# Scan stage: six PSUM banks as three rotating ones for inputs and three for states, and the vector engine's additions one scan later

### What does this kernel compute?

```python
x = h                                   # layernormed
xz = x @ in_proj_w; xi, z = jnp.split(xz, 2, axis=-1)
xc = silu(causal_conv4(xi) + conv_b)
dt_raw, Bs, Cs = split(xc @ x_proj_w)   # 1, 16, 16 columns
dt = softplus(dt_raw * dt_w + dt_b)
dA = jnp.exp(dt[..., None] * A)                         # [b, l, 512, 16]
dBx = dt[..., None] * Bs[:, :, None, :] * xc[..., None] # [b, l, 512, 16]
def step(h, inp):
    dA_t, dBx_t, C_t = inp
    h = jnp.clip(dA_t * h + dBx_t, -10000.0, 10000.0)
    y = jnp.einsum('bds,bs->bd', h, C_t)
    return (h, y)
_, ys = lax.scan(step, h0, xs)
y = (ys + xc * D) * silu(z)
h = h + y @ out_proj_w
```

### Which lines change?

Of eight PSUM banks, two stay with the side work. The other six were four for inputs (one for each `c`) and two for states (even and odd tiles); now inputs rotate through three and states through three. An input transpose waits for the scan three before it instead of four; a state transpose waits for the reader of the state three before it, which is of the other kind (even or odd). TensorE's order at a position was: a state transpose, the side work, at the last position of a group the first state transpose of that group, the input transpose four scans ahead. It is now: state transpose or transposes, input transpose three scans ahead, side work. VectorE's additions to `y` move from behind the first and third scan of the next group to behind the second and fourth. The clipping branch treats one `c` at a time.

```diff
@@ -495,7 +495,7 @@
         sem = lambda n: K["sem"]("s2_" + n)
         sb = lambda n, s, d=F32: ctx.enter_context(nc.sbuf_tensor("s2_" + n, s, d))
         h, ident, bank = K["h"], K["ident"], K["bank"]
-        DB, HB, X6, X7 = (0, 1, 2, 3), (4, 5), 6, 7
+        DB, HB, X6, X7 = 3, 3, 6, 7
         nm = Norm(ctx, nc, K, "s2n", (bank[X6], bank[X7]))
         w_in, w_x, w_dt, w_out = sb("w_in", [P, KD, 2 * INNER]), sb("w_x", [P, MI, 33]), sb("w_dt", [P, MI, P]), sb("w_out", [P, MI, D])
         par = sb("par", [P, 16 + 4 * MI])
@@ -525,6 +525,8 @@
             sem("w_pool"), sem("w_act"), sem("dA_ready"), sem("dBx_psum"), sem("hs_ready"), sem("hsT_psum"), sem("y_added"))
         part_ready, part_added = sem("part_ready"), sem("part_added")
         yT_psum, y2_ready, yg_ready, o_psum, h_ready = sem("yT_psum"), sem("y2_ready"), sem("yg_ready"), sem("o_psum"), sem("h_ready")
+        input_bank = lambda g, c: bank[(g * MI + c) % DB]
+        state_bank = lambda g, t: bank[DB + (g * TT + t) % HB]
         block = ctx.enter_context(nc.Block())
 
         @block.sync
@@ -595,20 +597,20 @@
                 if c == 0:
                     need(pe, w_pool, (g + 1) * 2)
                     need(pe, w_act, (g + 1) * 2)
-                need(pe, hs_ready, (g - 1) * MI + c + 1)
+                need(pe, hs_ready, g * MI + c - DB + 1)
                 for t in range(TT):
-                    mm = pe.transpose(bank[DB[c]][:, t * P:(t + 1) * P], w[:, g % 2, t, c * P:(c + 1) * P], ident[:, :])
+                    mm = pe.transpose(input_bank(g, c)[:, t * P:(t + 1) * P], w[:, g % 2, t, c * P:(c + 1) * P], ident[:, :])
                 mm.then_inc(dBx_psum, 1)
 
             def turn_state(g, t):
 
                 need(pe, hs_ready, (g + 1) * MI)
                 if t % 2 == 0:
+                    need(pe, part_ready, 2 * g + t // 2 - 1)
+                else:
                     need(pe, y_added, 2 * g + t // 2)
-                else:
-                    need(pe, part_ready, 2 * g + t // 2)
                 for c in range(MI):
-                    mm = pe.transpose(bank[HB[t % 2]][:, c * P:(c + 1) * P], hs[:, g % 2, c, t * P:(t + 1) * P], ident[:, :])
+                    mm = pe.transpose(state_bank(g, t)[:, c * P:(c + 1) * P], hs[:, g % 2, c, t * P:(t + 1) * P], ident[:, :])
                 mm.then_inc(hsT_psum, 1)
 
             def turn_y(n, c):
@@ -674,18 +676,19 @@
             for t in range(TT):
                 turn_dtx(0, t)
             turn_bounds(0)
-            for c in range(MI):
+            for c in range(DB):
                 turn_input(0, c)
             for b in range(B):
                 for q in range(S * MI):
                     g, k = b * S + q // MI, q % MI
                     if k < MI - 1 and g:
                         turn_state(g - 1, k + 1)
-                    beside(b, q)
                     if k == MI - 1:
                         turn_state(g, 0)
-                    if g + 1 < G:
-                        turn_input(g + 1, k)
+                    ahead = g * MI + k + DB
+                    if ahead < G * MI:
+                        turn_input(ahead // MI, ahead % MI)
+                    beside(b, q)
             for t in range(1, TT):
                 turn_state(G - 1, t)
             for c in range(MI):
@@ -751,7 +754,7 @@
                 else:
                     need(act, part_added, (b * (S - 1) + s - 2) * 2 + t // 2 + 1 if s > 1 else b * (S - 1) * 2)
                     to = part[:, t // 2, :]
-                act.activation(to, bank[HB[1]][:, :], ACT.Copy, scale=bc[:, b % 2, t, S + s:S + s + 1]).then_inc(part_ready, 1)
+                act.activation(to, state_bank(g, t)[:, :], ACT.Copy, scale=bc[:, b % 2, t, S + s:S + s + 1]).then_inc(part_ready, 1)
 
             def weigh(g, t):
                 b = g // S
@@ -880,30 +883,27 @@
                 need(dve, dA_ready, g * MI + c + 1)
                 need(dve, dBx_psum, g * MI + c + 1)
                 need(dve, hsT_psum, (g - 1) * TT)
-                dve.tensor_tensor_scan(hs[:, g % 2, c, :], dA[:, (g * MI + c) % AHEAD, :], bank[DB[c]][:, :], 0.0, ALU.mult, ALU.add).then_inc(hs_ready, 1)
-
-            def clipped_scans(g):
-
-                need(dve, dA_ready, (g + 1) * MI)
-                need(dve, dBx_psum, (g + 1) * MI)
+                dve.tensor_tensor_scan(hs[:, g % 2, c, :], dA[:, (g * MI + c) % AHEAD, :], input_bank(g, c)[:, :], 0.0, ALU.mult, ALU.add).then_inc(hs_ready, 1)
+
+            def clipped_scan(g, c):
+
+                need(dve, dA_ready, g * MI + c + 1)
+                need(dve, dBx_psum, g * MI + c + 1)
                 need(dve, hsT_psum, (g - 1) * TT)
-                for c in range(MI):
-                    dve.tensor_scalar(hs[:, g % 2, c, 0:1], bank[DB[c]][:, 0:1], -LIM, LIM, ALU.max, ALU.min)
+                dve.tensor_scalar(hs[:, g % 2, c, 0:1], input_bank(g, c)[:, 0:1], -LIM, LIM, ALU.max, ALU.min)
                 with dve.Fori(0, T - 1) as i:
                     dve.drain()
-                    for c in range(MI):
-                        dve.scalar_tensor_tensor(step_sum[:, c:c + 1], dA[:, (g * MI + c) % AHEAD, bass.ds(i + 1, 1)], hs[:, g % 2, c, bass.ds(i, 1)],
-                                                 bank[DB[c]][:, bass.ds(i + 1, 1)], ALU.mult, ALU.add)
+                    dve.scalar_tensor_tensor(step_sum[:, c:c + 1], dA[:, (g * MI + c) % AHEAD, bass.ds(i + 1, 1)], hs[:, g % 2, c, bass.ds(i, 1)],
+                                             input_bank(g, c)[:, bass.ds(i + 1, 1)], ALU.mult, ALU.add)
                     dve.drain()
-                    for c in range(MI):
-                        dve.tensor_scalar(hs[:, g % 2, c, bass.ds(i + 1, 1)], step_sum[:, c:c + 1], -LIM, LIM, ALU.max, ALU.min)
-                dve.drain().then_inc(hs_ready, MI)
+                    dve.tensor_scalar(hs[:, g % 2, c, bass.ds(i + 1, 1)], step_sum[:, c:c + 1], -LIM, LIM, ALU.max, ALU.min)
+                dve.drain().then_inc(hs_ready, 1)
 
             def add_y(g, t):
 
                 b, s = g // S, g % S
                 need(dve, hsT_psum, g * TT + t + 1)
-                factor, state = bc[:, b % 2, t, S + s:S + s + 1], bank[HB[0]][:, :]
+                factor, state = bc[:, b % 2, t, S + s:S + s + 1], state_bank(g, t)[:, :]
                 if s == 0:
                     need(dve, yT_psum, (b - 1) * MI)
                     dve.tensor_scalar(y[:, b % 2, t, :], state, factor, None, ALU.mult).then_inc(y_added, 1)
@@ -943,12 +943,9 @@
             def all_states(b, clipped):
                 for q in range(S * MI):
                     g, k = b * S + q // MI, q % MI
-                    if not clipped:
-                        scan(g, k)
-                    elif k == 0:
-                        clipped_scans(g)
-                    if g and k % 2 == 0:
-                        add_y(g - 1, k)
+                    (clipped_scan if clipped else scan)(g, k)
+                    if g and k % 2:
+                        add_y(g - 1, k - 1)
                     beside(b, q)
 
             nm.dve_stats(dve, 0)
```

### What does the profiler show before the change?

The page is one execution under the profiler, slowest core; times in us unless marked ns, Lnnn a source line. Parts: engine busy times, 40 slices in busy tenths (PEclk is TensorE's granted clock), DMA queues, the critical chain, the costliest instruction groups (busy, mean ns, idle before and its releaser), DMA issues. The chain is left out here.

```text
span 1989.8 us, 23062 instructions
## 1 busy us (share of the span) xinstructions
PE 1606.3 (81%) x7538; PEld 1127.0 (57%) x7538; DVE 1115.7 (56%) x1967; ACT 783.5 (39%) x1337; POOL 623.8 (31%) x562
## 2 busy tenths in 40 slices
PE   6999999995586787877766865768888719999997
PEld 4767676763465666656655521546656515566664
DVE  5788887874589888988974411444434331111111
ACT  4333433321688688697851310122112112222221
POOL 5222222221356656557761100000020322323232
PEclk9999999997699898998997977879999959999999
DMA  3001010001000000000007099029100193121211
GB/s 120 1 4 40 3 40 3 16 0 34 0 1 1 1 1 1 1 1 1 1 2 279 28 344 388 36 76 310 42 22 1 40 336 117 30 32 30 32 32 19
DMA packets 54799, 122.84 MB, mean 62 GB/s; under 512 B 8896, under 2 KB 41536, under 8 KB 46688
## 3 DMA queue, kind: packets, MB, share of 16 engines
q1 hardware_dynamic: 44896, 104.86, 15.3%
q0 software_dynamic: 9792, 16.60, 4.1%
HBM read 91.91 MB, written 29.53 MB: 61 GB/s over the span
## 5 line engine op out<-in xcount | busy, mean ns | idle before, releaser
L883 DVE TENSOR_TENSOR_SCAN s_hs<-s_dA,bank 128x512 f32<-128x512 f32 x256 | 299.9, 1202 | 3.9 <-PE bank L600 1.9
L611 PE MATMUL bank<-ident,s_hs 128*128 128x128 f32 x1024 | 170.8, 294 | 60.5 <-DVE s_hs L883 50.4
L600 PE MATMUL bank<-ident,s_w 128*128 128x128 f32 x1024 | 171.4, 295 | 47.4 <-DVE s_hs L883 34.1
L2155 PE MATMUL bank<-s_w,s_xT 128*128 x468 | 203.5, 571 | 1.7 <-DVE s_hh L2268 1.3
L1000 POOL TENSOR_TENSOR s_w<-s_dtxT,s_bc 128x512 f32<-128x512 f32 x128 | 133.0, 1041 | 164.7 <-PE bank L600 160.1
L742 ACT ACTIVATE s_dA<-s_dt,s_neg_a 128x512 f32<-128x512 f32 x256 | 174.3, 713 | 17.1 <-DVE s_hs L883 17.0
L611 PEld LDWEIGHTS bank<-ident,s_hs 128*128 128x128 f32 x1024 | 126.8, 150 | 83.9 <-DVE s_hs L883 65.1
L600 PEld LDWEIGHTS bank<-ident,s_w 128*128 128x128 f32 x1024 | 129.5, 152 | 78.1 <-DVE s_hs L883 41.1
L39 PE MATMUL bank<-xT,w_in_high 128*128 128x512 f32 x512 | 165.1, 399 | 2.0 <-DVE xT L294 2.0
L1009 POOL TENSOR_TENSOR s_y<-s_y,s_part 128x512 f32<-128x512 f32 x120 | 154.1, 1284 | 11.7 <-ACT s_part L754 11.7
L359 DVE SCALAR_TENSOR_TENSOR acc<-bank,taps,acc 128x511 f32<-128x511 f32 (+2 forms) x192 | 143.1, 746 | 24.9 <-ACT acc L248 20.4
(11 more groups left out here) (342 smaller groups left out, 2900.4 us busy)
## 6 DMA issues: line engine op xcount, KB each, us to landing
s_W<-in_s_W SPq DMA_DIRECT2D x32, 1024.0 KB, 19.5
expert_rows<-s_pad SPq DMA_DIRECT2D x8, 2193.0 KB, 22.2
s_Wg<-in_s_Wg SPq DMA_DIRECT2D x16, 1024.0 KB, 20.9
s_w<-in_s_w SPq DMA_DIRECT2D x8, 1408.0 KB, 14.0
s_w<-in_s_w SPq DMA_DIRECT2D x8, 640.0 KB, 15.4
w_in<-in_W_inT SPq DMA_DIRECT2D x4, 1024.0 KB, 6.9
w_out<-in_W_outT SPq DMA_DIRECT2D x4, 512.0 KB, 3.6
s_w_in<-in_s_in SPq DMA_DIRECT2D x2, 1024.0 KB, 5.0
```

The source lines that it names most:

```text
L600: mm = pe.transpose(bank[DB[c]][:, t * P:(t + 1) * P], w[:, g % 2, t, c * P:(c + 1) * P], ident[:, :])
L611: mm = pe.transpose(bank[HB[t % 2]][:, c * P:(c + 1) * P], hs[:, g % 2, c, t * P:(t + 1) * P], ident[:, :])
L883: dve.tensor_tensor_scan(hs[:, g % 2, c, :], dA[:, (g * MI + c) % AHEAD, :], bank[DB[c]][:, :], 0.0, ALU.mult, ALU.add).then_inc(hs_ready, 1)
L2155: mm = pe.matmul(bank[bk][:, 0:c1 - c0], xT[:, i % 3, k, :], w13[:, bass.ds(expert[i], 1), k, c0:c1].rearrange("p o c -> p (o c)"), start= ...
```

### What were the times without the change?

| | |
|---|---|
| time, median of 3 runs | 1992.93 us (1991.06 to 1996.14) |
| profiled execution: its own time | 1991.59 us |
| profiled execution: its span | 1989.8 us |
| scan stage, first to last scan start | 533.0 to 1028.3 us |
| granted TensorE clock, whole span | 0.915 of full speed |
| VectorE, all scans (line 883) | 299.9 us busy, 256 of 1202 ns |
| VectorE, additions to y (line 912) | 87.8 us busy, 120 of 731 ns; 34.7 us idle before them |
| TensorE transposes of states (line 611) | 170.8 us busy, 1024 |
| TensorE transposes of inputs (line 600) | 171.4 us busy, 1024 |

### What was predicted before the run?

The vector engine was taken to limit the scan stage, with about 46 us idle to win. Gains of 26 us (24 and 2) less costs of 9 (6 and 3) gave 17 us net: 1976 us, range 1964 to 1990.

### What happened to the run time?

About level: a run takes 0.48% more time than it did.

The changed kernel took 2002.22 us, median of 5 runs (2000.58 to 2003.84), against 1992.93 us before (1987.62 to 1996.14 over 5 runs): a ratio of 1.0048 with a 95% interval of 1.0029 to 1.0067. It is slower by about 9 us; 1976 us was forecast, in a range of 1964 to 1990. The profiled execution has a span of 1998.9 us.

The account below looks back on a forecast made before the run.

Parts of the forecast that it names:

- The vector engine is the limit of the stage, so a wait taken from it is time won: Scan stage, 533 to 1028 us: vector engine busy 449.25 of 495.50 us, so about 46 us idle can be won.
- The additions' waits go: Vector engine's additions to y wait 32.7 us for TensorE's state transposes; about 24 us of this was expected to go.
- Of that 24 us is won: Scan stage: about 24 of the 32.7 us before additions, and 2 us of smaller waits, counted as gain.
- Side work that starts a scan later costs about 6 us at the convolution: Projection, tap and convolution chain comes a scan later; first convolution waits 0.3 to 0.8 us, twelve times, some 6 us.
- Three input banks instead of four cost 3 us where TensorE is full: Inputs only three scans ahead in the scan stage: a further 3 us lost where the tensor engine is saturated.
- No arithmetic is added: Scan stage keeps 256 scans, 128 additions to y and the same transposes, so cannot go below about 450 us.
- The strongest way to the other side: TensorE falls behind with three input banks; twelve projection pairs each stall 3 us, 36 against 26 won: 2003 us; slower 0.10.

### Why was the forecast wrong?

The change took away nearly all the waits that it aimed at, those of the vector engine before its additions to `y` (32.7 us before, 0.4 after), and nothing showed in the time, because they came back where the vector engine next takes a result of another engine: the waits at four such joins grew from 11.2 to 50.6 us. On top came two costs that the sum priced too low, each measured by undoing it alone in the changed kernel:

- Three input banks instead of four put one more scan into a chain through GpSimd in front of each sequence's first `gate_y`, the vector instruction that takes the transposed `y` of the sequence before. With GpSimd's addition to `y` moved ahead of its weighing at that one place, the fifth of a sequence's 64 scans, the kernel took 1992.38 us instead of 2002.22, a ratio of 1.0004 (0.9988 to 1.0021) to the kernel before, and the scan stage 496.5 us instead of 505.7.
- TensorE's side work (projections and output products) stood behind the wait for a free input bank. Put back ahead of the transposes, save at that same place, it gave 1995.06 us, and a stage of 497.4 us.

Together the two are more than the 9 us that were lost, and they were not undone together.

**The vector engine is the limit of the stage, so a wait taken from it is time won.** Right for the quiet stretches, where a pair of scans and an addition follow each other without a gap, before and after. Wrong for the stretches with side work, and this was the step that failed: from an average of 449 busy of 495 us the forecast took the 46 idle us as the time that can be won, and counted 26 us of waits removed as 26 us won. In the 9 us up to the point where the vector engine of the changed kernel copies the factors B and C, for which it waits 4.6 us, TensorE is busy 9.00 us and VectorE 4.29. There a wait of VectorE is slack, not loss.

**The additions' waits go.** Right, and more fully than forecast: 32.7 us became 0.4, not 9.

**Of that 24 us is won.** Wrong. With the additions alone put back in the changed kernel 27.9 us of waits before them returned and the time stayed, 2001.85 us, with a stage of 502.3 us instead of 505.7; the waits at factor copy, convolution and step size fell from 36.0 to 11.9 us. With the factor copy alone placed two scans later its 13.8 us of waits went, 14.4 us more were spent before additions and scans, and the time stayed as well, 2003.58 us. A wait removed at one instruction counts only if what comes behind it in the engine's program is ready earlier too.

**Side work that starts a scan later costs about 6 us at the convolution.** The cost is real, its size was off, and two joins were left out. The convolution's waits grew from 1.1 to 13.5 us, 12 instead of 6; the factor copy got 13.8 and the step size 8.7, which the sum did not have. The order explains only a part of these 36.0 us: with the side work put back ahead, 24.5 us of them remain and the stage is 8.3 us shorter. On the old banks with the early additions the same order costs 22.2 us of the stage. The side work needs only to be ahead of the wait for the scan that frees an input bank: placed between state and input transposes, the stage is within 0.7 us of that (1996.96 us in all).

**Three input banks instead of four cost 3 us where TensorE is full.** The forecast looked only at whether a scan finds its input in time; it does, such waits stay at 1.9 us. It did not look at who else waits for an input transpose. GpSimd's weighing does, and behind it in GpSimd's program stands the last addition to `y` of the sequence before, which the transposes of `y` and `gate_y` need. The waits at `gate_y` grew from 10.1 to 14.6 us, and from the vector engine's normalised copy for the next sequence to the first `gate_y` it took 8.3 us before and 11.5 after. With four input banks and only TensorE's side work put last it took 8.8 and 8.3 us, with the additions alone put back in the changed kernel 10.85 us: most of the growth goes with the banks, some 0.65 us with the later additions. This is the chain whose undoing gave back 10 us in time and 9.2 us of the stage.

**No arithmetic is added.** Right by the program, but VectorE was busy 1120.8 us instead of 1115.7 over the span. The scans took 2.5 us more, the normalised copies 2.0 (5.9 to 7.9 us) and the step sizes 2.9 (10.9 to 13.8); smaller differences go both ways. The copies are the same instructions on the same data and ran longer beside GpSimd, as the last section shows.

**The strongest way to the other side** named the right time, 2003 us, by luck, with a wrong mechanism: scans or convolutions stalled 3 us by each of twelve projection pairs. One convolution in a sequence waits about 3 us, and TensorE's projection was not late for it. In the third of these sequences it ended at 857.26, 2.3 us before ScalarE took it, which had activations and two table loads in front of it and was busy 5.37 of the 5.40 us up to the convolution step:

```profile
852.38 1.28 ACT L716 ACT_TABLE_LOAD   x1
...
855.38 1.88 PE L550 MATMUL bank<-s2n_xT,s_w_in 128*128 128x512 f32 x4
...
855.88 1.28 ACT L778 ACT_TABLE_LOAD   x1
...
859.60 0.76 ACT L704 ACTIVATE s_acc<-bank,s_par 128x512 f32<-128x512 f32 x1
...
860.40 0.75 DVE L834 SCALAR_TENSOR_TENSOR s_acc<-bank,s_par,s_acc 128x511 f32<-128x511 f32 x1 [2.97 <-ACT s_acc L704]
```

So in these stretches the vector engine meets a full ScalarE as well as a full TensorE; no run lightened the load of either.

What stays open: undoing the order gives back 7 us and undoing the GpSimd chain 10 us, more than the 9 us that were lost. Whether both together would bring the time under that of the kernel before, and by how much, was not tried, so what the three state banks and the later additions are worth by themselves is bounded only loosely: in the old order of TensorE, with the GpSimd chain still long, the stage took 2.1 us more than before.

### What carries over to other kernels?

Idle time of the busiest engine is a gain only where that engine is the limit of that very stretch: look at each wait's window, and if another engine is full there (here TensorE 9.00 of 9.00 us, or ScalarE 5.37 of 5.40), expect the wait to come back at the next join. When buffers are taken from one use, list everything that waits for the event of filling them, on every engine, and what stands behind those waits in each engine's program; here the scan had its input in time and the addition right behind a weighing on another engine did not. And in the program of an engine, work that waits for no buffer goes ahead of a wait for one, not behind it: here that order was worth 8.3 us of the stage.

### What did the runs show of the hardware?

Four vector instructions that read and write only SBUF ran longer the more GpSimd worked at the same time. They are the normalised copies of a sequence (line 458), here in the changed kernel and then in the one with GpSimd's addition moved ahead (start, us):

```profile
537.07 1.97 DVE L458 TENSOR_SCALAR s2n_xn<-h,s2n_mv,s2n_rstd 128x256 f32<-128x256 f32 x4
...
666.16 2.98 DVE L458 TENSOR_SCALAR s2n_xn<-h,s2n_mv,s2n_rstd 128x256 f32<-128x256 f32 x4
```

```profile
666.54 3.93 DVE L458 TENSOR_SCALAR s2n_xn<-h,s2n_mv,s2n_rstd 128x256 f32<-128x256 f32 x4
667.41 2.59 POOL L1006 TENSOR_TENSOR s_y<-s_y,s_part 128x512 f32<-128x512 f32 x2
```

With one GpSimd operation running beside them (one weighing of 1.04 us) they took 1.97 us, with two (the weighing and one addition) 2.98, with three 3.93: each addition of about 1.3 us beside them lengthened them by about 1 us, while the additions kept their length within 0.05 us. The Trainium skill, "SBUF — State Buffer", section "SBUF: two separate sides", says that a pair of SBUF ports is held as an exclusive lock for a whole instruction, either by GpSimd or by a vector instruction in a two-port mode or with two SBUF inputs (the latter against a GpSimd instruction that reads SBUF), and that the other blocks. No row shows in which mode the copies ran. The trace agrees in kind: the vector instructions lose most of the time in which the additions run, 0.95 to 1.0 us of 1.3.

Around the first `gate_y` TensorE ran at the lower of its two clocks (1.2 instead of 2.4 GHz), and in the changed kernel for longer. Four transposes took 1.06 us instead of 0.60, with a granted clock of 0.50 in this window of the changed kernel:

```profile
811.00:818.00 7.00, 4.46 (x22) 4.09 (x21) 3.13 (x5) 2.63 (x4) 3.29 (x4) 0.50 0.01 2
```

The clock fell ahead of this stretch: TensorE had been idle 1.82 us before 804.11, and four transposes took 0.63 us there and 1.12 us at 805.79; then it waited 2.91 us for the scan behind the normalised copies. In the kernel before it fell there too (1.11 us for four transposes at 803.18) but rose sooner: 0.64 from the normalised copy to the first `gate_y` against 0.50, and 1.00 from there to the first convolution step against 0.85 in the changed kernel. With GpSimd's addition moved ahead it was 0.50 and then 0.99. So a part of what the GpSimd chain costs, 0.8 to 0.9 us a sequence behind the first `gate_y`, went together with a clock that rose later; what share the clock alone has, no run separates.
